# A hybrid convolution, attention and spectral kernel: preparatory work reordered across its first two stages, and one set of loads in the last

### What is the reference?

```python
# layer 0
red = einsum('bchw,oc->bohw', gn(x), w_reduce) + b_reduce
ker = einsum('bohw,ko->bkhw', red, w_span) + b_span      # 49 taps for each of 8 groups
x = x + einsum('bgckhw,bgkhw->bgchw', patches(gn(x)), ker)
# layer 1
t = to_tokens(x)
t = t + attn(ln(t), w_qkv, w_proj, b_proj)
for i, frac in enumerate((1, 2, 4, 8)):
    u = ln(t)[:, :T // frac]
    U_plus, U_minus = stu_conv(phi, u, 8192)              # rfft, times rfft(phi), irfft
    out = einsum('btkd,k,kde->bte', U_plus, sigma ** 0.25, M_phi_plus[i])
    out += einsum('btkd,k,kde->bte', U_minus, sigma ** 0.25, M_phi_minus[i])
    outs.append(pad(out + ar_u(M_u[i], u)))
t = t + sum(stack(outs) * weights)                        # weights from log_weights + gumbel
```

### What was edited?

The tables are computed on VectorE ahead of `phi`'s largest value, and TensorE's transposes follow that order. `taps`, the involution's weights and the raw statistics `bn` get their own buffers, which live through the first two blocks. GpSimd zeroes `taps` in the first block, behind the clears of the filter planes, all of which now wait for `wave_ready`. The weights are loaded and `bn_stats` is taken in the first block. In the last block GpSimd's queue waits for the first spectra before it issues the loads of the first group's matrices.

```diff
@@ program: buffers @@
+        stP = ExitStack()
+        taps = sb("taps", [KROWS, GC, 16, WINP], F16, on=stP)
+        bn = sb("bn", [P, B, NCH, 6], on=stP)
+        ws_raw = sb("ws_raw", [98, 4, 3, CR], on=stP)
+        ws32 = sb("ws32", [KROWS, GC * TAPS], on=stP)
+        wr_raw = sb("wr_raw", [3 * CR, P], on=stP)
+        bred = sb("bred", [3 * CR, 2], on=stP)
...
@@ first block, sync @@
                     for b in range(B):
                         sp.dma_start(X[:, b], x_v[:, b]).then_inc(x_in, 16)
+                    for n in range(3):
+                        sp.dma_start(wr_raw[n * CR:(n + 1) * CR], w_reduce).then_inc(cw_in, 16)
+                        sp.dma_start(bred[n * CR:(n + 1) * CR, 0:1], b_reduce.rearrange("(c a) -> c a", a=1)).then_inc(cw_in, 16)
+                        sp.dma_start(ws_raw[:, :, n], w_span.rearrange("(t r) o -> r t o", r=98)).then_inc(cw_in, 16)
+                    sp.dma_start(ws32[3 * CR:KROWS, :], bass.AP(b_span.tensor, 0, [[0, 2], [1, GC * TAPS]])).then_inc(cw_in, 16)
@@ first block, gpsimd @@
+                    pool.wait_ge(wave_ready, 1)
                     nc.gpsimd.memset(zero_v[:, :, 1, 0:8 * VK * 2], 0.0).then_inc(filt_zero, 1)
                     nc.gpsimd.memset(zero_v[:, :, 0, 0:7 * VK * 2], 0.0).then_inc(filt_zero, 1)
                     nc.gpsimd.memset(zero_v[:, :, 0, 15 * VK * 2:], 0.0).then_inc(filt_zero, 1)
+                    nc.gpsimd.memset(taps[:], 0.0).then_inc(tap_zero, 1)
@@ first block, tensor: wave's transposes first, wq and wp last @@
                     pe.wait_ge(consts, 5)
-                    pe.wait_ge(phi_rowmax, 1)
-                    nc.tensor.transpose(psB[0:1, :], phi_m[:, 0:1], ident[:]).then_inc(phi_maxT, 1)
...
                     last.then_inc(wave_T, 1)
+                    pe.wait_ge(phi_rowmax, 1)
+                    nc.tensor.transpose(psB[0:1, :], phi_m[:, 0:1], ident[:]).then_inc(phi_maxT, 1)
...
@@ first block, vector @@
-                    dve.wait_ge(phi_ld, 48)
-                    nc.vector.tensor_reduce(phi_m[:, 0:1], h_raw[:], AX.XY, ALU.max,
-                                            apply_absolute_value=True).then_inc(phi_rowmax, 1)
-                    dve.wait_ge(phi_maxT, 1)
-                    nc.vector.tensor_reduce(phi_m[0:1, 1:2], psB[0:1, :], AX.X, ALU.max).then_inc(phi_max, 1)
                     dve.wait_ge(counted, 3)
...
                                                    op1=ALU.mult).then_inc(wave_ready, 1)
+                    dve.wait_ge(phi_ld, 48)
+                    nc.vector.tensor_reduce(phi_m[:, 0:1], h_raw[:], AX.XY, ALU.max,
+                                            apply_absolute_value=True).then_inc(phi_rowmax, 1)
+                    dve.wait_ge(phi_maxT, 1)
+                    nc.vector.tensor_reduce(phi_m[0:1, 1:2], psB[0:1, :], AX.X, ALU.max).then_inc(phi_max, 1)
                     dve.wait_ge(phi_bc, 1)
...
                     link(nc.vector.tensor_copy(wprojT[:], psA[:, 3]))
+                    dve.wait_ge(x_in, 16 * B)
+                    for b in range(B):
+                        for c in range(NCH):
+                            last = nc.vector.bn_stats(bn[:, b, c], X[:, b, c * CH:(c + 1) * CH])
+                    last.then_inc(counts, 1)
@@ second block: the same loads, the memset and bn_stats go @@
-                    nc.gpsimd.memset(taps[:], 0.0).then_inc(tap_zero, 1)
                     nc.gpsimd.memset(strip[:], 0.0).then_inc(frame, 1)
...
-                    dve.wait_ge(x_in, 16 * B)
-                    for b in range(B):
-                        for c in range(NCH):
-                            last = nc.vector.bn_stats(bn[:, b, c], X[:, b, c * CH:(c + 1) * CH])
-                    link(last)
+                    dve.wait_ge(counts, 1)
                     for b in range(B):
                         last = nc.vector.bn_aggr(cstat[:, b], bn[:, b])
@@ last block, gpsimd @@
+                    pool.wait_ge(u_in[0], groups[0].per_load)
                     load_matrices(groups[0])
```

More of the change, by code:

```diff
@@ L141, in program @@
         x_in = sem("x_in")
+        stP = ExitStack()
[5 more added lines that the diff above has]
+        bred = sb("bred", [3 * CR, 2], on=stP)
+        cw_in = sem("cw_in")
+        tap_zero = sem("tap_zero")
+        counts = sem("counts")
         st0 = ExitStack()
@@ L275, in _ @@
                     last.then_inc(wave_T, 1)
+                    pe.wait_ge(phi_rowmax, 1)
+                    nc.tensor.transpose(psB[0:1, :], phi_m[:, 0:1], ident[:]).then_inc(phi_maxT, 1)
+                    pe.wait_ge(phi_max, 1)
+                    nc.tensor.matmul(psB[:, 0:1], one_row[:], phi_m[0:1, 1:2], start=True, stop=True).then_inc(phi_bc, 1)
                     pe.wait_ge(phi_scaled, 1)
@@ L290, in _ @@
                         last.then_inc(filt_mm, 1)
+                    pe.wait_ge(weights_in, 48)
+                    for t in range(3):
+                        nc.tensor.transpose(psA[:, t], wq_raw[:, t], ident[:])
+                    nc.tensor.transpose(psA[:, 3], wp_raw[:], ident[:]).then_inc(wT_ready, 1)
                 @block.scalar
@@ L404, in _ @@
                     link(nc.vector.tensor_copy(wprojT[:], psA[:, 3]))
+                    dve.wait_ge(x_in, 16 * B)
[3 more added lines that the diff above has]
+                    last.then_inc(counts, 1)
         st1 = ExitStack()
         with st1:
-            taps = sb("taps", [KROWS, GC, 16, WINP], F16, on=st1)
             strip = sb("strip", [P, 2, 8, GRID, 10], on=st1)
@@ L414, in program @@
             win = sb("win", [WINP, 2, 8, P], on=st1)
-            ws_raw = wide[0:98, 0:384].rearrange("p (t n o) -> p t n o", t=4, n=3)
-            ws32 = wide[0:KROWS, 384:384 + GC * TAPS]
             ws_hi = wide[0:KROWS, 776:776 + GC * TAPS // 2].bitcast(F16)
             ws16 = wide[0:KROWS, 972:972 + GC * TAPS // 2].bitcast(F16)
-            wr_raw = wide[0:3 * CR, 1168:1168 + P]
             wr_n = wide[0:3 * CR, 1296:1296 + P]
-            bn = wide[:, 1424:1424 + B * NCH * 6].rearrange("p (b c x) -> p b c x", b=B, c=NCH)
             m_raw = sb("m_raw", [P, 2, NE, P], on=st1)
@@ L429, in program @@
             wrT = sb("wrT", [P, 3 * CR], on=st1)
-            bred = sb("bred", [3 * CR, 2], on=st1)
             bred_n = sb("bred_n", [3 * CR, 1], on=st1)
@@ L437, in program @@
             psX = ps("psX1", [P, 2 * CH], st1)
-            cw_in = sem("cw_in")
             raw_in = sem("raw_in")
@@ L459, in program @@
             frame = sem("frame")
-            tap_zero = sem("tap_zero")
             gmean = sem("gmean")
@@ L486, in _ @@
                 def _(sp):
[L487 to L491, removed]
                     for k in range(NK):
@@ L820, in _ @@
                         unit(B - 1, cl, cl < 3)
+        stP.close()
         SHARED = B * T
```

### Where does the old version spend its time?

One profiled execution on the slowest core, in us unless ns is written; L12 is line 12 of the kernel. 1 busy time (PEld: TensorE's weight loads), 2 busy tenths in 40 slices (PEclk: granted clock), 3 DMA queues, 4 the chain that ended last, 5 costly groups with the idle time before them and its releaser, 6 DMA issues.

```text
span 2765.3 us, 79196 instructions
## 1 busy us (share of the span) xinstructions
PE 2443.3 (88%) x34045; PEld 1948.4 (70%) x34045; DVE 1717.9 (62%) x2320; ACT 1452.6 (53%) x1834; POOL 485.9 (18%) x468
## 2 busy tenths in 40 slices
PE   2198989957997698689999999999899998999998
PEld 1177777745665444368888888888788887787887
DVE  4655555585887634457666766673666763664663
ACT  1033333365776404456666666663566663664663
POOL 2433544402331019610000000001100001000000
PEclk9599999998999999989999999999999999999999
DMA  5011111109000129854554454445333335454211
GB/s 191 27 43 41 49 34 50 42 3 265 14 3 2 47 107 325 311 115 103 116 115 105 105 116 114 102 87 152 69 68 66 61 62 114 56 59 87 30 28 37
DMA packets 173466, 243.46 MB, mean 88 GB/s; under 512 B 46309, under 2 KB 110151, under 8 KB 170503
## 3 DMA queue, kind: packets, MB, share of 16 engines
q1 hardware_dynamic: 160807, 184.70, 29.6%
q0 software_dynamic: 12448, 55.58, 6.3%
HBM read 176.21 MB, written 105.07 MB: 102 GB/s over the span
## 4 chain that ended last, share of the span: by engine, by line
PE 53%; DMA 3%; DVE 1%; ACT 1%; issue 0%; SPq 0%; POOL 0%; DVEq 0%; POOLq 0%
PE psZ L1690 37%; PE psC L1670 13%; PE psZ L1714 3%; DMA area<-ufreq 2%; DVE Y L1811 1%; PE psT L1703 1%; DMA xo<-spill 1%; ACT Y L1767 1%; SPq L1577 0%; SPq L1575 0%; SPq L1574 0%; POOL area L1645 0%; POOL out_x L1641 0%; ACT zT L1784 0%; ACT area L1776 0%
## 5 line engine op out<-in xcount | busy, mean ns | idle before, releaser
L1811 DVE SCALAR_TENSOR_TENSOR Y<-psC,scales,Y 128x1024 f16<-128x1024 f32 x768 | 976.7, 1283 | 458.4 <-ACT Y L1767 458.3
L1690 PE MATMUL psZ<-Y,M 128*128 128x256 f16 x9216 | 1169.8, 275 | 0.0
L1767 ACT ACTIVATE Y<-psC,scales 128x1024 f16<-128x1024 f32 (+2 forms) x864 | 879.5, 1020 | 513.0 <-PE psC L1670 482.3
L1690 PEld LDWEIGHTS psZ<-Y,M 128*128 128x128 f16 x9216 | 867.9, 96 | 148.9
L1670 PE MATMUL psC<-F,area 128*128 128x64 f16 (+2 forms) x6144 | 482.2, 223 | 56.2 <-DMA area<-ufreq 26.6
L1670 PEld LDWEIGHTS psC<-F,area 128*128 128x128 f16 (+1 forms) x6144 | 363.7, 99 | 123.4 <-DVE Y L1811 51.9
L670 ACT ACTIVATE win<-psX 100x1024 f32<-100x1024 f32 x128 | 131.0, 1023 | 216.5 <-PE psX L610 216.5
L781 DVE COPY wide<-psW 100x1024 f32<-100x1024 f32 x128 | 152.2, 1219 | 38.5 <-PE psW L598 36.8
L610 PE MATMUL psX<-weights,strip 128*100 128x128 f32 x1024 | 142.6, 284 | 24.3 <-issue 13.5
L610 PEld LDWEIGHTS psX<-weights,strip 128*100 128x100 f32 x1024 | 114.7, 134 | 37.4 <-issue 22.9
L1632 POOL DMA_DIRECT2D ufreq<-ufreq x42 | 21.0, 499 | 604.4 <-PE psC L1670 604.4
(11 more groups left out here) (222 smaller groups left out, 2404.7 us busy)
## 6 DMA issues: line engine op xcount, KB each, us to landing
area<-ufreq SPq DMA_DIRECT2D x84, 512.0 KB
ufreq<-shared SPq DMA_DIRECT2D x48, 512.0 KB, 5.6
area<-ufreq SPq DMA_DIRECT2D x168, 128.0 KB
ufreq<-ufreq POOLq DMA_DIRECT2D x42, 512.0 KB, 4.2
filt_rows<-filt SPq DMA_DIRECT2D x12, 1152.0 KB
F<-filt_rows SPq DMA_DIRECT2D x48, 288.0 KB
X<-in_x SPq DMA_DIRECT2D x4, 2048.0 KB, 16.5
mats<-mt SPq DMA_DIRECT2D x16, 512.0 KB, 3.3
```

The lines of the kernel that those rows point to most:

```text
L1690: last = nc.tensor.matmul(psZ[:, s, 0:COLS], M[:, mh, kq], bass.AP(Y, first, [[8 * YP, P], [across, 2], [XS, 2], [2, XS // 2]]), start=(kq ...
L1767: nc.scalar.activation(dst, src, ACT.Copy, scale=scales[:, 0:1]).then_inc(y_hi, 1)
L1811: nc.vector.scalar_tensor_tensor(out=low, in0=src, scalar=scales[:, 0:1], in1=high, op0=ALU.mult, op1=ALU.subtract).then_inc(y_lo, 1)
```

### What were the times without the change?

| what | value |
|---|---|
| time, median of 3 | 2764.14 us |
| the profiled execution's time | 2767.05 us |
| its span | 2765.3 us |
| busy PE / DVE / ACT / POOL, share of the span | 88% / 62% / 53% / 18% |
| `phi` landed, reduction on DVE starts | 26.46 us |
| tables begin (cast of the counts, L343) | 28.18 us |
| scaled `phi` begins (L365), lasts | 45.05 us, 0.62 us |
| last operation of DVE in the first block (L404) | 70.67 us, 0.28 us |
| second block begins on POOL (L503) | 76.51 us |
| first strip begins on POOL (L535) | 124.06 us |
| constants of the first block end on POOL (L250) | 5.27 us |
| three clears of filter planes on POOL (L252 to L254) | 5.21, 4.57 and 0.73 us |
| first loads of `M` issued (L1612) | 1166.15 us |
| first matmul that reads `M` (L1690) | 1198.67 us |

### Did it help?

Change in run time: -0.92%.

| | before | changed |
|---|---|---|
| time, median (lowest to highest) of 4 runs each | 2764.43 us (2763.86 to 2766.61) | 2740.66 us (2737.35 to 2741.28) |
| ratio, 95% interval | | 0.9908 (0.9896 to 0.9920) |
| the profiled execution's time, its span | 2767.05, 2765.3 us | 2737.35, 2735.6 us |
| first strip (end of the preparation) | 124.06 us | 105.75 us |
| issue of the first spectra to the first matmul of the last block | 1165.69 to 1182.26 us: 16.57 | 1145.40 to 1154.46 us: 9.06 |

The interval stands for 22.1 to 28.7 us of 2764.4. The ratio itself stands for 25.4 us, the difference of the medians is 23.8. The two stretches named gained 18.3 and 7.5 us, together 25.8.

The account below looks back on a forecast made before the run. TensorE was taken to bound most of the span, idle in the preparation and at the last stage's start: 2764.1 - 18.3 (29.8 - 11.5, first two stages) - 7 (matrices) = 2738.8 us; predicted 2739, range 2728 to 2748.

Parts of the forecast that it names:

- The first block, forecast to end at 88.0 us: First stage: VectorE ends it at 70.95 - 2.5 + 19.1 = 87.6 us; second stage starts at 88.0 instead of 76.5.
- the tables wait for GpSimd's constants: First stage, VectorE: first cast waits for constants (5.3 us); tables, moved ahead of phi's arrival, end near 21.8 instead of 44.75.
- the rescaling of phi end at 43.1: First stage, VectorE: rescaling expected at 43.1 us instead of 45.7, behind GpSimd's memsets, which run until 43.
- the 2.5 forecast: First stage: only 2.5 us of gain come of moving the tables, with the rescaling at 43.1 instead of 45.7.
- That the memsets hold the rescaling: First stage: phi's large rescaling on VectorE stands until GpSimd's clears of filter planes (10.4 us) and taps (10.8 us) end.
- a rescaling that is not held: First stage: if the memsets do not hold phi's rescaling, 14 us more are gained; no separate chance given.
- strongest way to a slower kernel: GpSimd's 21 us of memsets stretch to 40 beside arriving x, matrices 2.5 us late: 2767 us; slower had chance 0.02.
- the first block 11.5 us longer: First stage: 19.1 us of statistics move in behind the gate arithmetic; second stage starts at 88.0 instead of 76.5.
- the second 29.8 shorter: Second stage: 19.1 us of statistics gone, and 16.4 us until the strips' memset ends become 5.7, 10.7 us less.
- 7 us forecast: Last stage: holding back 2.10 MB of matrices, 8.1 us of all 16 DMA engines, frees some 7 us of first matmul's wait.
- The matrices landed in time: Last stage: matrices are needed 16 us after the first matmul, and 11.6 us to landing fits.

### Why was the prediction right, and which of its steps missed?

The kernel became 23.8 us faster, 2764.4 to 2740.7 (ratio 0.9908, interval 0.9896 to 0.9920, which stands for 22.1 to 28.7 us); forecast were 2739 us and 25.3 us of gain. The main cause is the shorter preparation: the first strip, before which TensorE has little to do (23 us busy of 124 before), came at 105.75 us instead of 124.06, 18.3 us sooner. The runs that took the change apart were made on one chip, where the kernel before took 2767.42 us. With the first two blocks changed alone the kernel took 2746.68 us, ratio 0.9931. The rest is the wait for the first spectra in the last block, 9.06 instead of 16.57 us; with only the matrices' loads held back the ratio was 0.9981.

**The first block, forecast to end at 88.0 us, ended at 88.02, but by luck: two misses cancelled.** The prediction had the tables wait for GpSimd's constants and end at 21.8 us, and the rescaling of phi end at 43.1. The cast of the counts, their first step, did not wait: it started at 3.23 us, beside them. The tables ended at 20.10 and the rescaling at 41.69, 4.0 us sooner than before and not 2.5. The other miss was to carry the following matmuls over at their old length: the filters' matmuls (48 in the trace) took 18.43 us instead of 16.38. In the kernel before:

```profile
44.80 1.54 PE L273 MATMUL psT<-weights,wave 128*128 128x128 f32 x6 [13.31 <-DVE wave L359]
45.05 0.62 DVE L365 TENSOR_SCALAR h_n<-h_raw,phi_m 128x768 f32<-128x768 f32 x1
46.13 16.38 PE L287 MATMUL psF<-h_n,wave 128*96 128x384 f32 x48
47.42 0.27 PEld L287 LDWEIGHTS psF<-h_n,wave 128*96 128x96 f32 x1 [0.36 <-issue]
47.84 0.17 PEld L287 LDWEIGHTS psF<-h_n,wave 128*96 128x96 f32 x1 [0.16 <-issue]
...
49.01 0.60 ACT L303 ACTIVATE filt_sb<-psF 96x384 f16<-96x384 f32 x1 [1.76 <-PE psF L287]
```

In the changed kernel:

```profile
46.98 0.28 PEld L302 LDWEIGHTS psF<-h_n,wave 128*96 128x96 f32 x1 [0.36 <-issue]
...
47.44 0.17 PEld L302 LDWEIGHTS psF<-h_n,wave 128*96 128x96 f32 x1 [0.18 <-issue]
```

These rows put the loss at the head of the matmuls: the first eviction by ScalarE came 4.2 us behind their start (41.75 to 45.94) and 2.9 before (46.13 to 49.01). At first the weight loads stood 0.64 us apart, later 0.32; the slow pace lasted until 47.44 us in the changed kernel, 5.7 us behind the start, and until 47.84 us before, 1.7 behind it. Before, the six transposes of the tables ran directly ahead (44.80 us); now TensorE was idle for 13.0 us. The length of that pause explains little of it: in the run where the taps were zeroed later, TensorE was idle for only 1.36 us ahead of the same matmuls, and the first eviction still came 4.19 us behind their start (the slow pace ended at 4.4 us instead of 5.7). The granted clock was 1.00, the 2.4 GHz level, in the records of both stretches, so what slowed the first ones is not shown. The matmuls began 4.4 us sooner than before (41.75 instead of 46.13) and took 2.0 us longer, so VectorE came to the statistics 2.3 us sooner, near the 2.5 forecast.

**That the memsets hold the rescaling was right, and is shown.** The rescaling, an operation from SBUF to SBUF, stood from 29.21 to 41.69 us, through the rest of GpSimd's row of memsets (41.29). With the memset of the taps held until phi was rescaled, it took 0.88 us, the first strip came at 93.72 us, and the kernel took 2729.73 us (ratio 0.9868). The same memset beside VectorE's operations that read PSUM cost nothing (0.59 and 0.58 us each), nor did 8 MB of `x` arriving. So the change left some 11 us in this order of its own making; the prediction had put 14 us on a rescaling that is not held. Its strongest way to a slower kernel, memsets that stretch from 21 to 40 us beside the arriving `x`, did not come: they took 21.1 us (20.16 to 41.29). The Trainium skill says in "SBUF — State Buffer", section "SBUF: two separate sides", that a VectorE operation in a 2-port mode and a GpSimd operation exclude each other and whoever starts first keeps the port pair for the whole instruction. The trace agrees on the exclusion, with 12.48 us for an operation of 0.62. No row shows whether the rescaling ran in such a mode. The hold lasted longer than one instruction here: it went over two boundaries between memsets, at 29.9 and 30.5 us.

**Statistics in the first block: 19.1 us in, 19.1 out, net a few.** The forecast counted the first block 11.5 us longer and the second 29.8 shorter; measured were 11.5 (76.51 to 88.02) and 29.8 (47.55 to 17.73). With the statistics put back into the second block the first strip came at 111.06 us and the median was 2747.42 us (ratio 0.9928, interval 0.9903 to 0.9952, which overlaps that of the change, so this size rests on the trace). So moving them was worth 5.3 us, the time for which the filters' store still ran. The other 13.0 of the 18.3 us are read from the traces and were not separated further by runs. In the second block the weights are there and the taps are clear, so the stretch from its start to the end of the strips' memset, which holds the scaling of the weights, shrank from 16.4 us (76.51 to 92.91) to 5.7 (88.02 to 93.71): 10.7 us. The other 2.3 are those of the earlier tables.

**The matrices: 7 us forecast, 7.5 in the trace.** The step was that the mixing matrices, loaded beside the first spectra, took 8.1 us of the DMA engines' time from them. With their loads held back in the kernel before, the wait fell from 16.57 to 9.27 us; with them issued at once in the changed kernel it rose from 9.06 to 15.50. The time with the matrices alone held back was 2761.01 us, 2.2 to 8.0 us of gain. The Trainium skill's page "DMA: Bandwidth & Descriptors" says under "Queues, rings and completion order" that a DMA engine serves the queues that have work in turn, packet by packet. The runs agree in that the spectra, issued first, were still held back by what another queue issued 0.5 us later; no row shows single packets. The matrices landed in time, for the first mixing matmul followed 16.4 us behind the first matmul of the block in both kernels.

The timed gain (23.8 us) lies 2.0 under the sum of the two stretches (25.8); both are inside the interval of 22.1 to 28.7 us. Untouched stretches scattered as much: the one behind the preparation by 5.2 us over six profiles.

### What carries over to other kernels?

Before moving a clear onto GpSimd "beside" VectorE, look at what VectorE must do next: one SBUF-to-SBUF rescaling of 0.62 us took 12.5 us beside a row of memsets, and one wait ahead of the last memset gave 11 us back. Work moved from one block into the one ahead, where each block waits for all of the one before it, is worth only what it hides there; read the wait that ends that block first (here 5.3 of 19.1 us). Transfers that are needed 16 us later should be issued behind the ones that TensorE waits for, even if their queue is idle.

### What did the runs show of the hardware?

- A held operation need not slip in at the next boundary between memsets. In three kernels (the changed one, the same with the matrices issued at once, and the same with the statistics put back) the rescaling of phi, issued at 29.1 to 29.5 us, stood past the end of one memset (29.9) and of the next (30.5) until the third was through at 41.3. With a wait for it behind the memset that starts at 29.84 it ran ahead of or beside that one: it ended at 30.31, and the memset, 0.73 us long elsewhere, took 1.14. What decides at the first boundary is open.
- VectorE's three operations with two inputs in SBUF (128x384, the angles) took 1.91 us in all beside GpSimd's selections and 1.68 alone; the selections took 0.40 and 0.93 us instead of 0.29 and 0.53. That is a slowdown on both sides, and no long hold.
- 48 matmuls of 384 columns took 16.38 us directly behind six transposes, 18.43 us behind 13.0 us of idle TensorE and 17.82 us behind 1.36 us of it, at the same recorded granted clock of 1.00. Their weight loads stood 0.64 us apart at first and 0.32 later. The cause is open.
